# Two graph attention layers on one core: the low parts of the second layer's features on GpSimd

**Profile.** One profiled execution on the slowest core, in us unless ns is written; L12 is line 12 of the kernel. 1 busy time (PEld: TensorE's weight loads), 2 busy tenths in 40 slices (PEclk: granted clock), 3 DMA queues, 4 the chain that ended last, 5 costly groups with the idle time before them and its releaser, 6 DMA issues.

```text
span 832.3 us, 24481 instructions
## 1 busy us (share of the span) xinstructions
PE 784.3 (94%) x9337; PEld 718.0 (86%) x9337; DVE 712.3 (86%) x1587; ACT 545.4 (66%) x1666; POOL 167.2 (20%) x235
## 2 busy tenths in 40 slices
PE   7779988999999999999999999999999999999995
PEld 6568967998899988999899988899889998998884
DVE  4699878799988999799988998889988998997395
ACT  4767882877758676777858677576857767554331
POOL 0000000021610046010630126101450116211231
PEclk9799999999999999999999999999999999999998
DMA  8226341335235233444233352352433341240011
GB/s 272 102 83 173 111 70 51 91 128 174 70 110 155 105 126 83 116 142 147 83 92 98 120 179 73 111 172 82 126 90 97 122 159 53 86 126 2 14 39 56
DMA packets 75470, 89.27 MB, mean 107 GB/s; under 512 B 35984, under 2 KB 62288, under 8 KB 75344
## 3 DMA queue, kind: packets, MB, share of 16 engines
q1 hardware_dynamic: 75344, 87.62, 34.9%
HBM read 71.70 MB, written 8.55 MB: 96 GB/s over the span
## 4 chain that ended last, share of the span: by engine, by line
PE 57%; DVE 24%; issue 6%; ACT 5%; DMA 4%; POOL 3%; SPq 0%; POOLq 0%; DVEq 0%; ACTq 0%
PE acc L726 12%; PE acc L728 12%; PE acc L727 12%; PE pair_ps L668 10%; DVE p L1158 8%; PE pair_ps L656 7%; DVE p L1167 5%; PE htr_ps L664 2%; DVE v L1377 2%; DVE hT L1180 2%; ACT z L863 1%; POOL rstd L1086 1%; DMA y<-in_x_dram 1%; DVE v L1353 1%; DVE rden L1172 1%
## 5 line engine op out<-in xcount | busy, mean ns | idle before, releaser
L726 PE MATMUL acc<-v,p 128*128 128x129 f16 (+1 forms) x2528 | 497.2, 231 | 8.6 <-DVE v L1353 3.8
L728 PE MATMUL acc<-v,p 128*128 128x129 f16 (+1 forms) x2528 | 496.7, 230 | 0.0
L727 PE MATMUL acc<-v,p 128*128 128x129 f16 (+1 forms) x2528 | 496.5, 230 | 0.0
L1158 DVE SCALAR_TENSOR_TENSOR p<-G,ug,mask 128x1024 f32<-128x1024 f32 x248 | 317.6, 1281 | 4.1 <-DMA G<-g_rows 4.1
L726 PEld LDWEIGHTS acc<-v,p 128*128 128x128 f16 x2528 | 249.6, 99 | 18.6 <-DVE v L1367 5.6
L727 PEld LDWEIGHTS acc<-v,p 128*128 128x128 f16 x2528 | 248.5, 98 | 13.9
L728 PEld LDWEIGHTS acc<-v,p 128*128 128x128 f16 x2528 | 247.0, 98 | 6.6
L1093 POOL TENSOR_TENSOR y<-y,bias 128x256 f32<-128x256 f32 x48 | 47.2, 988 | 388.8 <-DMA y<-in_x_dram 388.3
L668 PE MATMUL pair_ps<-w,hT 128*128 128x258 f32 x512 | 121.7, 382 | 3.6 <-ACT raw L1006 2.0
L852 ACT ACTIVATE z<-acc,rden 128x128 f32<-128x128 f32 x256 | 89.5, 368 | 45.7 <-DVE rden L1172 44.1
L668 PEld LDWEIGHTS pair_ps<-w,hT 128*128 128x128 f32 x512 | 92.6, 190 | 17.6 <-DVE hT L1180 2.8
(11 more groups left out here) (171 smaller groups left out, 972.8 us busy)
## 6 DMA issues: line engine op xcount, KB each, us to landing
adj<-in_adj_dram SPq DMA_DIRECT2D x64, 512.0 KB, 5.1
G<-g_rows SPq DMA_DIRECT2D x38, 512.0 KB, 4.1
x_t<-in_x_dram SPq DMA_DIRECT2D x64, 128.0 KB, 3.8
y<-in_x_dram SPq DMA_DIRECT2D x48, 128.0 KB, 4.0
out_dram<-y SPq DMA_DIRECT2D x48, 128.0 KB, 1.7
raw<-in_x_dram SPq DMA_DIRECT2D x16, 128.0 KB, 3.5
out_dram<-raw SPq DMA_DIRECT2D x16, 128.0 KB, 1.8
xT<-x_parts SPq DMA_TRANSPOSE x56, 2.6
```

The lines of the kernel that those rows point to most:

```text
L726: nc.tensor.matmul(dst, p_hi, v_lo, start=(s == 0), stop=False)
L727: nc.tensor.matmul(dst, p_hi, v_hi, start=False, stop=False)
L728: return nc.tensor.matmul(dst, p_lo, v_hi, start=False, stop=(s == T - 1))
L1158: nc.vector.scalar_tensor_tensor(out=p[:, (par + u) % 2, s, :], in0=pair_ps[:] if in_psum else G1[:, u % 2, :], scalar=ug1[:, par, 0, s * ...
```

**Starting point.**

| what | value |
|---|---|
| time, median of 3 runs | 835.25 us |
| the profiled execution's own time | 834.44 us |
| its span in the profile | 832.3 us |
| TensorE (PE) busy | 784.3 us, 94% |
| weight loads of TensorE (PEld) | 718.0 us, 86% |
| VectorE (DVE) busy | 712.3 us, 86% |
| ScalarE (ACT) busy | 545.4 us, 66% |
| GpSimd (POOL) busy | 167.2 us, 20% |
| mean granted clock of TensorE | 0.987 |

**Computes.**

```python
def gat_layer(x, mask, W, a_src, a_dst, bias, concat):
    xl = (x @ W).reshape(B, N, H, F)
    asrc = jnp.einsum('bnhf,hf->bnh', xl, a_src)
    adst = jnp.einsum('bnhf,hf->bnh', xl, a_dst)
    e = leaky_relu(asrc[:, :, None, :] + adst[:, None, :, :], 0.2)
    e = jnp.where(mask[..., None], e, -1e9)
    attn = softmax(e, axis=1)
    out = jnp.einsum('bsdh,bshf->bdhf', attn, xl)
    ...
h = elu(gat_layer(x, mask, W1, ..., concat=True))    # 4 heads of 128
h = gat_layer(h, mask, W2, ..., concat=False)        # 1 head of 256
x = layernorm(x + h)
```

**Patch.** For seven of the eight batches the subtraction leaves VectorE. GpSimd first multiplies the f32 features in place by their scale (`scale2`), as soon as ScalarE has made the high part, and then subtracts the high part from them (`low_part2`); it does so for all eight blocks at the start of a body, the scaling one block ahead. VectorE keeps the low part of the one column with the scale itself (`low_column2`, in slot 16), and TensorE waits for it with a semaphore of its own. The last batch stays on VectorE.

```diff
+                            if split and s == 0:
+                                pe.wait_ge(column2_lo, i)
...
+                def scale2(n, i):
+
+                    q = (i - 1) * T + n + 1
+                    pool.wait_ge(v2_hi, q)
+                    nc.gpsimd.tensor_scalar(raw2[:, n, 0:D], raw2[:, n, 0:D], E2[:, n:n + 1], None, ALU.mult).then_inc(v2_scaled, 1)
+
+                def low_part2(n, i):
+
+                    q = (i - 1) * T + n + 1
+                    pool.wait_ge(v2_scaled, q)
+                    nc.gpsimd.tensor_tensor(v2s[:, n, 1, 0:D], raw2[:, n, 0:D], v2s[:, n, 0, 0:D], ALU.subtract).then_inc(v2_lo, 1)
+
+                def low_parts2(i):
+
+                    for n in range(T + 1):
+                        if n < T:
+                            scale2(n, i)
+                        if n >= 1:
+                            low_part2(n - 1, i)
+
                 def body(i, par):
                     l1, l2, nxt = has(i)
+                    if split and l1 and l2:
+                        low_parts2(i)
...
-                def low_part2(n, i):
+                def low_column2(i):
+
                     _, v_s = v2_buffers(i)
-                    dve.wait_ge(v2_hi, (i - 1) * T + n + 1)
-                    if n == 0:
-                        nc.vector.scalar_tensor_tensor(out=v_s[:, :, 1, D], in0=E2[:], scalar=VSCALE,
-                                                       in1=v_s[:, :, 0, D], op0=ALU.mult, op1=ALU.subtract)
+                    dve.wait_ge(v2_hi, (i - 1) * T + 1)
+                    nc.vector.scalar_tensor_tensor(out=v_s[:, :, 1, D], in0=E2[:], scalar=VSCALE,
+                                                   in1=v_s[:, :, 0, D], op0=ALU.mult, op1=ALU.subtract).then_inc(column2_lo, 1)
+
+                def low_part2_last(n):
+                    _, v_s = v2_buffers(B)
+                    dve.wait_ge(v2_hi, (B - 1) * T + n + 1)
                     nc.vector.scalar_tensor_tensor(out=v_s[:, n, 1, 0:D], in0=raw2[:, n, 0:D], scalar=E2[:, n:n + 1],
                                                    in1=v_s[:, n, 0, 0:D], op0=ALU.mult, op1=ALU.subtract).then_inc(v2_lo, 1)
...
-                        if split and l1 and l2 and 0 <= L - L_LOW2 < T:
-                            low_part2(L - L_LOW2, i)
+                        if split and l1 and l2 and L == 2 * T:
+                            low_column2(i)
```

More of the change, by code:

```diff
@@ L77, in build_gat @@
     L_HIGH2 = 7
-    L_LOW2 = 16
     L_P2 = 3 * T
@@ L282, in one_pass @@
             v2_lo = sem("v2_lo")
+            v2_scaled = sem("v2_scaled")
+            column2_lo = sem("column2_lo")
             v1_ready, v2_ready = (v1_lo, v2_lo) if split else (v1_hi, v2_hi)
@@ L1416, in body @@
                             if split and closes(i) and s + 2 < T:
-                                low_part2(s + 2, B)
+                                low_part2_last(s + 2)
                         if nxt and u == H:
@@ L1474, in body @@
                             bias_last_residuals(slice(half, half + GB))
-                        if split and l1 and l2 and 0 <= L - L_LOW2 < T:
-                            low_part2(L - L_LOW2, i)
+                        if split and l1 and l2 and L == 2 * T:
+                            low_column2(i)
                         if split and ends(i) and L == SLOTS - 2:
+                            low_column2(B)
                             for n in range(GB):
-                                low_part2(n, B)
+                                low_part2_last(n)
                         if ends(i) and L == SLOTS - 1:
+                            if split:
+                                dve.wait_ge(column2_lo, B)
                             for n in range(2):
```

**After the run.** About level: a run takes 0.32% less time than it did.

The changed kernel takes 832.13 us (median of 11 runs, 829.96 to 833.68), against 834.73 us for the kernel before in the same comparison. The ratio is 0.9968, with a 95% interval of 0.9958 to 0.9978: 2.6 us faster, a small gain that is clear of the noise.

The account below looks back on a forecast made before the run. The prediction took TensorE to bound the kernel: 835.25 us, less 1.5 us for recovered TensorE waits, plus 0.7 us for weights that come late, gave 834.5 us, range 830.5 to 839.5.

Parts of the forecast that it names:

- TensorE bounds the kernel: In 360 to 380 us TensorE is busy 19.91 of 20 us; 3.8 us off VectorE returns only what TensorE loses.
- At most 0.64 us a batch: Ceiling on the gain: TensorE loses 0.55 us in 340 to 360 us and 0.09 in 360 to 380.
- 0.2 us of it a batch: Expected gain, 1.5 us in all: much of TensorE's loss is transposes waiting for ScalarE's z, only partly set by VectorE.
- GpSimd's operations cost VectorE 0.4 us each: In 342 to 358 us, sixteen GpSimd operations a batch cost VectorE 6.6 us if all collide, 3.3 if eight do.
- The loss fills VectorE's 4.0 us of slack there: In 340 to 360 us the collision loss roughly fills VectorE's 4.0 us idle; the 3.8 us saved later absorbs the rest.
- 0.1 us a batch, 0.7 us, for weights that come late: Added loss in each of seven batches, for weights that at times come late: 0.1 us each, 0.7 us in all.
- The other side: All collide: VectorE 2.6 us behind at the change of heads, TensorE waits about 1 us a batch; slower by over 0.5%: 0.20.

**Why the prediction was right in outcome, and which steps of it missed.**

(A body is one pass of the kernel's 40 slots, about 97 us; slots 0 to 31 hold the first layer of one batch.) The main cause: the subtractions left slots 16 to 23, where VectorE has hardly any idle time (0.2 of 20 us), for a stretch that begins in slot 7, where it had 4 of 20 us. That they went to GpSimd is not what gained. Made by VectorE itself in slots 8 to 15 they give 832.43 us, a ratio of 0.9967, as the change does with 832.13 us and 0.9968. The path is VectorE's reciprocal, then ScalarE's scaling, behind it in order ScalarE's copy out of PSUM, then TensorE's transpose: that wait fell from 8.2 to 5.1 us. With only the copy put ahead of the scaling, and VectorE untouched, it fell to 0.4 us and the kernel took 830.69 us.

- **TensorE bounds the kernel, so 3.8 us off VectorE a batch give back only what TensorE waits.** Right. With the subtractions made by nobody, VectorE was busy 21.8 us less (690.5 after 712.3; 3.1 us a batch, not 3.8, as they overlap their neighbours) and the kernel took 828.52 us, 6.0 us less; with GpSimd making them it won 2.6 us.
- **At most 0.64 us a batch, from TensorE's busy time in 340 to 380 us.** The number came close to what six bodies won (0.54 to 1.13 us), but for a wrong reason, and as a ceiling it does not hold. The 0.55 us of 340 to 360 us did not move at all (19.45 us busy before and after). The gain is at 378 and 384 us: 0.25 us of which 0.09 show as idle, because the matmul ahead is drawn busy for 0.22 us, and 0.38 us of which 0.22 show, behind the end of the stretch that was read. Idle time should be read at the wait that ends the chain, and by the distance between starts.
- **0.2 us of it a batch, 1.5 us in all, as VectorE sets ScalarE's copy to z (the one out of PSUM) only partly.** This is the term that was mis-sized. VectorE set it nearly whole there: by the start of the first projected block's copy, which opens a body's second half, bodies 1 to 6 won 4.2 us, about 0.7 us each.
- **GpSimd's operations cost VectorE 0.4 us each, 3.3 to 6.6 us a batch.** Too high for each, and near at the lower end for a batch. Against the kernel with none of them, VectorE was busy 20.9 us longer, 3.0 us a batch and 0.19 us an operation. The two that were read before had both hit a full VectorE; of the sixteen some hit idle time, or were stretched themselves and cost VectorE nothing.
- **The loss fills VectorE's 4.0 us of slack there.** Right. In bodies 1 to 6 the third of VectorE's eight elu instructions, at the end of that stretch, starts 0.7 to 0.8 us later than before, counted from the first, and the fourth 0.1 to 0.2 us earlier.
- **0.1 us a batch, 0.7 us, for weights that come late.** Wrongly spread. In six bodies it is nothing; in the last body with a first layer, where TensorE has no projections and VectorE is full throughout, all of it falls due: TensorE's waits for weights there grew from 0.3 to 0.9 us. With GpSimd's work left out in that body alone the kernel took 829.39 us, 2.7 us less than the changed one (by the ratios, 0.9929 and 0.9968, 3.3 us); with it left out everywhere 828.52 us. Against the kernel before, that body lost 0.5 us.
- **The other side: all collisions in full, 2.6 us behind at the change of heads, 842 us.** It did not happen, but the way is real, and was priced low. When VectorE kept a subtraction of the same size in slots 16 to 23 beside GpSimd's work, the kernel took 848.92 us; when GpSimd began only in slot 16, 849.66 us.

The sum so came out in its range (834.5 predicted, 832.13 measured, 830.5 to 839.5), with a gain of 4.2 us in place of 1.5, and a loss of 0.5 us in place of 0.7, read from the two traces. The net gain was forecast at 0.8 us and is 2.6 by the medians, three times as much; that the range held it is due to its width, and in part luck. The Trainium skill, "SBUF — State Buffer", section "Who interferes with whom", says that a VectorE instruction with two inputs in SBUF contends with a GpSimd instruction that reads SBUF, and one with at most one such input, outside the modes that use two ports, does not. By that rule the instruction that makes the low part of x (two inputs) should grow and the reciprocals, which read PSUM, should not; the trace agrees: 428 to 584 ns on average, and 162 to 160 ns.

The last body with a first layer shows what the collisions cost where VectorE is full. With the same 82 instructions of VectorE, from 5 us ahead of its first copy out of PSUM to its first projected block, it was busy 48.62 us beside GpSimd's work and 44.97 us without, and the body was 3.0 us longer. No engine waited for a low part, so this is the collisions and not the work itself. They cost as much there as the subtractions on VectorE had: the kernel before was only 0.5 us faster in this body. What stays open is how far each single collision goes, as GpSimd's spans in the profile are rough. That GpSimd's work begun in slot 16 costs 17.5 us against the change is read as the same collisions (3.3 us of VectorE a batch) where no slack takes them up: bodies 1 to 6 were 3.0 us longer each, in the mean, but no run separates this from the rest of the move.

**What to carry to other kernels.**

Ask of a busy engine when it is late, not how much it does: VectorE's own subtractions moved eight slots ahead won 2.1 us here (834.55 to 832.43, a ratio of 0.9967), as much as handing them to GpSimd did (0.9968), and GpSimd's work moved eight slots back lost 17.5 us (832.13 to 849.66). Moving it on the same engine is the test to make before a second engine is brought in, which pays for its help with collisions. And where a late result holds up something that doesn't need it, only because both stand in order on one engine (here the copy behind the scaling), changing that order is cheaper than hurrying the result: it won 4.3 us against the change's 2.6.

**What the runs showed of the hardware.**

- A GpSimd subtraction of 128x256 takes 0.67 us beside an idle VectorE and 1.2 us beside a busy one; the scaling in place ranges from 0.92 to 2.4 us. On VectorE the losses are smaller, 0.25 us in the weights at 356.87 us and 0.47 us in the low part of x at 345.45 us. The same page of the Trainium skill, section "SBUF: two separate sides", says that whichever of the two starts first holds the shared pair for the whole instruction and the other is blocked. The trace agrees roughly where GpSimd comes second: the subtraction of 353.16 us ended 0.50 us after the weights beside it did, and it takes 0.67 us alone. It doesn't where VectorE comes second: the weights that began at 356.87 us, 0.03 us after a GpSimd scaling of 0.93 us, ended 0.25 us late, not 0.90, and those at 352.59 us, begun 0.60 us before the end of a scaling, were not late at all. In the whole changed kernel no weights of 128x1024 took over 1.71 us, 0.44 more than the usual 1.27, and those begun 0.7 to 0.8 us before the end of a scaling took at most 1.43. GpSimd's spans in the profile are rough, so the instant at which it holds the pair can't be read from them.
- In the profile a matmul of 129 columns is drawn 0.22 us long while the next starts 0.055 us later. So the first 0.16 us or so of a gap between them do not count as idle: a transpose that started 0.25 us late showed 0.09.
